# Scale steps of the weights in pairs, statistics of x1 on ScalarE, and down products over three banks in a decoder layer

## The edit

Maxima, scales and reciprocals of the weights are taken for two neighbouring pieces in one instruction. The sum of each x1 tile comes from the accumulator of the DVE instruction that forms it; ScalarE turns it into minus the mean and squares the centred tile with a sum, in place of BN statistics and aggregates. The down products of the slots use banks 5, 6 and 5, and those of the last slot are computed in two halves of 128 columns, in banks 6 and 0, each with a sum and a store of its own. Two banks instead of three take the turned chunks, in rotation. The attention product of the last slot has bank 4 instead of 7. The orders of calls on all engines are new.

```diff
+PAIR_ROWS = [4] * (GATE_UP_PIECES // 2) + [16] * ((NPIECE - GATE_UP_PIECES) // 2)
...
-        PV_BANK = 7
+        PV_BANK = (7, 7, 7, 4)
...
-        TURN_BANK = (3, 4, 6)
+        TURN_BANK = (3, 4)
...
-        DOWN_BANK = 5
+        DOWN_BANK = (5, 6, 5)
+        LAST_BANKS = (6, 0)
...
+            def mean2_of(t):
+                act.wait_ge(x1_made, t + 1)
+                copy(minus_mean2[:, t:t + 1], x1_sum[:, t:t + 1], scale=-1.0 / D).then_inc(mean2_made, 1)
+
+            def squares2_of(t):
+
+                act.wait_ge(mean2_made, t + 1)
+                act.wait_ge(xn_turned, t // 2 + 1)
+                a.activation(nrm[:, t, :], X[:, t, :], ACT.Square, bias=minus_mean2[:, t:t + 1], scale=1.0,
+                             accum_out=x1_squares[:, t:t + 1]).then_inc(x1_squared, 1)
...
                 elif c == 0:
-                    pe.wait_ge(out_ready, s)
...
+                    pe.wait_ge(out_ready, s - 1)
+                    if s == PAIRS - 1:
+                        pe.wait_ge(hy_made, s * NCH + 1)
...
+                else:
+                    for half, bank in enumerate(LAST_BANKS):
+                        for k in h_part_turns(s, c):
+                            last = mm(ps[:, bank, 0:P], hqT[:, s % 2, k * P:(k + 1) * P], wd[:, k * D + half * P:k * D + (half + 1) * P],
+                                      start=(k == 0), stop=(k == KI - 1))
+                        if k == KI - 1:
+                            last.then_inc(down_made, 1)
...
                 v.scalar_tensor_tensor(X[:, t, :], ps[:, (2, 4)[h] + i // 2, (i % 2) * D:(i % 2 + 1) * D],
-                                       col(COL_INV_COUNT + t), X[:, t, :], ALU.mult, ALU.add).then_inc(x1_made, 1)
-
-            def stats2_tile(t):
-                ve.wait_ge(x1_made, t + 1)
-                v.bn_stats(st2[:, t, :], X[:, t, :]).then_inc(stats2, 1)
-
-            def aggregate2(p):
-                ve.wait_ge(stats2, 2 * p + 2)
-                for t in pair_tiles(p):
-                    last = v.bn_aggr(mv2[:, t, :], st2[:, t, :])
-                last.then_inc(mean_var2, 1)
+                                       col(COL_INV_COUNT + t), X[:, t, :], ALU.mult, ALU.add,
+                                       accum_out=x1_sum[:, t:t + 1]).then_inc(x1_made, 1)
...
-            def w_maxima(q):
-                ve.wait_ge(in_raw[q // 4], 16)
-                v.tensor_reduce(piece_maxima(q), in_max_rows(blocks(piece(raw, q)), q), AX.X, ALU.max, apply_absolute_value=True).then_inc(w_maxed, 1)
...
+            def w_maxima(j):
+                ve.wait_ge(in_raw[j // 2], 16)
+                v.tensor_reduce(pair_maxima(j), in_pair_rows(blocks(pair_piece(raw, j)), j), AX.X, ALU.max, apply_absolute_value=True).then_inc(w_maxed, 1)
+
+            def w_scales_of(j):
+                ve.wait_ge(w_maxed, j + 1)
+                v.tensor_scalar(in_pair_rows(pair_scales(2, j), j), pair_maxima(j), TIE_DOWN / FP4_TOP, SCALE_FLOOR, ALU.mult, ALU.max).then_inc(w_scale_made, 1)
+                v.tensor_scalar(in_pair_rows(pair_scales(1, j), j), pair_maxima(j), 1.0 / FP4_TOP, SCALE_FLOOR, ALU.mult, ALU.max).then_inc(w_scale_made, 1)
+
+            def w_inverses(j):
+                ve.wait_ge(w_scale_made, 2 * j + 1)
+                v.reciprocal(pair_scales(3, j), pair_scales(2, j)).then_inc(w_inv, 1)
...
+            def last_half(half):
+                s, c = PAIRS - 1, slice(half * P, (half + 1) * P)
+                ve.wait_ge(down_made, s + 1 + half)
+                v.tensor_tensor(X[:, own(s), c], ps[:, LAST_BANKS[half], 0:P], X[:, own(s), c], ALU.add).then_inc(out_ready, 1)
```

More of the change, by code:

```diff
@@ L162, in decoder_layer @@
         X = sb("X", [P, TILES, D])
-        st1, st2 = (sb(n, [P, TILES, 6]) for n in ("st1", "st2"))
-        mv1, mv2 = (sb(n, [P, TILES, 2]) for n in ("mv1", "mv2"))
+        st1 = sb("st1", [P, TILES, 6])
+        mv1 = sb("mv1", [P, TILES, 2])
+        x1_sum, minus_mean2, x1_squares = (sb(n, [P, TILES]) for n in ("x1_sum", "minus_mean2", "x1_squares"))
         var_eps1 = sb("var_eps1", [P, TILES])
@@ L249, in decoder_layer @@
         y_made, x1_made = (sem(n) for n in ("y_made", "x1_made"))
-        stats2, mean_var2, gate_scaled, hid_made, nrm_made = (
-            sem(n) for n in ("stats2", "mean_var2", "gate_scaled", "hid_made", "nrm_made"))
+        mean2_made, x1_squared, gate_scaled, hid_made, nrm_made = (
+            sem(n) for n in ("mean2_made", "x1_squared", "gate_scaled", "hid_made", "nrm_made"))
         powers_ready, powers_made = sem("powers_ready"), sem("powers_made")
@@ L307, in in_twos, with pair_piece, pair_scales, in_pair_rows @@
             return t.rearrange("p (a b) -> p a b", b=2) if len(t.shape) == 2 else t.rearrange("p (a b) k -> p a b k", b=2)
-        def in_max_rows(t, q):
-            b = 2 if q < GATE_UP_PIECES else 8
+        def pair_piece(t, j):
+            lo, n = PIECES[2 * j]
+            return t[:, lo:lo + 2 * n]
+        def pair_scales(row, j):
+            lo, n = PIECES[2 * j]
+            return w_scales[:, row - 1, lo // QBLOCK:(lo + 2 * n) // QBLOCK]
+        def in_pair_rows(t, j):
+            b = PAIR_ROWS[j]
             return t.rearrange("p (a b) -> p a b", b=b) if len(t.shape) == 2 else t.rearrange("p (a b) k -> p a b k", b=b)
[L313 to L316, removed]
+        def pair_maxima(j):
+            b = PAIR_ROWS[j]
+            n = 2 * PIECES[2 * j][1] // QBLOCK // b * (b + 1)
+            return w_max[:, j * W_MAX_ROOM:j * W_MAX_ROOM + n].rearrange("p (a b) -> p a b", b=b + 1)[:, :, 0:b]
         def own_cols(t, k, h):
@@ L390, in _ @@
             load_raw(2)
-            for s in range(PAIRS):
+            for s in range(PAIRS - 1):
                 sp.wait_ge(out_ready, s + 1)
                 sp.dma_start(d_out[s], X[:, own(s), :]).then_inc(stored, 16)
-            sp.wait_ge(stored, 16 * PAIRS)
+            for half in range(2):
+                c = slice(half * P, (half + 1) * P)
+                sp.wait_ge(out_ready, PAIRS + half)
+                sp.dma_start(d_out[PAIRS - 1][:, c], X[:, own(PAIRS - 1), c]).then_inc(stored, 16)
+            sp.wait_ge(stored, 16 * (PAIRS + 1))
         @block.gpsimd
@@ L546, in _ @@
             masks()
+            zero_rows()
             inverses_low()
@@ L549, in _ @@
             w_scale(1)
+            w_scale(2)
             w_add(0)
             w_subtract(0)
-            w_rescaled(0)
-            w_scale(2)
             w_scale(3)
-            w_scale(4)
             w_add(1)
             w_add(2)
+            w_add(3)
+            gate_weights_low()
+            w_scale(4)
+            w_scale(5)
             w_subtract(1)
-            w_add(3)
             w_subtract(2)
-            w_scale(5)
-            w_scale(6)
-            gate_weights_low()
+            w_subtract(3)
+            w_rescaled(0)
             w_rescaled(1)
-            w_rescaled(2)
             w_add(4)
-            w_subtract(3)
+            w_subtract(4)
             powers_of(0)
             powers_of(1)
-            w_subtract(4)
+            w_rescaled(2)
+            w_rescaled(3)
             powers_of(2)
             values(0)
+            w_scale(6)
+            powers_of(3)
+            w_scale(7)
             values(1)
             values(2)
-            w_rescaled(3)
-            add_hid(0)
-            powers_of(3)
             values(3)
             w_add(5)
+            w_subtract(5)
+            w_rescaled(4)
+            add_hid(0)
+            add_hid(1)
             w_add(6)
-            w_subtract(5)
+            w_scale(8)
             w_subtract(6)
-            w_scale(7)
-            w_scale(8)
+            w_scale(9)
+            add_hid(2)
+            values(4)
+            add_hid(3)
+            values(5)
+            w_scale(10)
             w_add(7)
+            w_add(8)
             w_subtract(7)
[L587 to L591, removed]
             gate_mixed(0)
             x2_slot(0)
-            values(5)
-            add_hid(2)
-            rstd3_slot(0)
+            pad_h()
             w_subtract(8)
-            add_hid(3)
-            w_scale(10)
-            w_scale(11)
             gate_mixed(1)
@@ L603, in _ @@
             values(6)
+            values(7)
+            rstd3_slot(0)
             rstd3_slot(1)
-            values(7)
+            w_scale(11)
             gate_mixed(2)
@@ L855, in h_turned_copy @@
                 turns = h_part_turns(s, c)
-                copy(hqT[:, s % 2, turns.start * P:turns.stop * P],
-                     flat[:, TURN_BANK[c] * 512:TURN_BANK[c] * 512 + len(turns) * P]).then_inc(hqT_copied, 1)
+                bank = TURN_BANK[(s * NCH + c) % 2]
+                copy(hqT[:, s % 2, turns.start * P:turns.stop * P], ps[:, bank, 0:len(turns) * P]).then_inc(hqT_copied, 1)
             normalise1_own(0)
             normalise1_own(1)
+            xn_turned_high(0)
             inner_copy()
-            xn_turned_high(0)
             xn_turned_high(1)
@@ L874, in _ @@
```

(270 more changed lines are left out.)

243 lines of the change are left out of this document (98 added, 145 removed).

## The computation

```python
x = x + L0_attn(layernorm(x))            # cumulative sums over tokens at rank 64, then WO
x = x + L0_xattn(layernorm(x), context)  # causal attention over x and the context, with a gate
x = x + L0_ffn(layernorm(x))             # gate, up, down (256 -> 704 -> 256)

def fp4_linear(x, w):                    # used for gate, up and down
    return einsum(fp4_quant_dequant(x), fp4_quant_dequant(w))

def fp4_quant_dequant(x):                # blocks of 16 along the last dim
    scale = max(max(abs(xb)) / 6.0, 1e-12)
    xn = xb / scale
    return GRID[searchsorted(MID, abs(xn))] * sign(xn) * scale
```

## The kernel as it stood

| What | Value |
|---|---|
| time of the profiled execution | 119.28 us |
| its span, first to last instruction | 117.5 us |
| busy: PE / DVE / POOL / ACT | 99.0 / 97.7 / 92.7 / 72.0 us |
| chain that ended last, by engine | DVE 39%, PE 38%, issue 6%, DMA 6%, POOL 5%, ACT 3% |
| ACT busy in 30 to 40 us, 40 to 50 us | 6.19 us, 6.52 us |
| POOL busy in 40 to 50, 50 to 60, 60 to 70 us | 7.79 us, 9.47 us, 9.92 us |
| granted TensorE clock, all cores | 1.000 |

### One profiled run, no edit

The page is one execution under the profiler, slowest core; times in us unless marked ns, Lnnn a source line. Parts: engine busy times, 40 slices in busy tenths (PEclk is TensorE's granted clock), DMA queues, the critical chain, the costliest instruction groups (busy, mean ns, idle before and its releaser), DMA issues.

```text
span 117.5 us, 2003 instructions; the slowest of 8 cores (116.5 to 117.5 us)
## 1 busy us (share of the span) xinstructions
PE 99.0 (84%) x520; PEld 79.4 (68%) x520; DVE 97.7 (83%) x335; ACT 72.0 (61%) x185; POOL 92.7 (79%) x137
## 2 busy tenths in 40 slices
PE   3008999899999877699999999798969799999991
PEld 0008978447778654688989788585837577898870
DVE  0453699999999999999999999976999999998301
ACT  4022463699967038949995879948589249467220
POOL 6870058798699599799899999899899999997700
DMA  3799999930000000000000000000000000010111
GB/s 75 172 309 212 244 356 343 309 129 0 0 6 0 0 0 0 3 6 0 0 0 0 0 0 0 6 0 0 0 0 6 0 0 0 6 45 0 45 45 45
DMA packets 3370, 6.92 MB, mean 59 GB/s; under 512 B 463, under 2 KB 1948, under 8 KB 3232
## 3 DMA queue, kind: packets, MB, share of 16 engines
q1 hardware_dynamic: 3360, 6.80, 19.6%
HBM read 6.28 MB, written 0.52 MB: 58 GB/s over the span
## 4 chain that ended last, share of the span: by engine, by line
DVE 39%; PE 38%; issue 6%; DMA 6%; POOL 5%; ACT 3%; SPq 1%; DVEq 0%; POOLq 0%; ACTq 0%
PE ps L1264 9%; PE ps L1021 6%; DMA early<-rank_weights 6%; PE ps L1023 5%; PE ps L1022 5%; PE ps L1215 3%; DVE by_rank L1488 3%; DVE early_low L1396 3%; DVE X L1539 2%; DVE nT_low_parts L1396 2%; PE ps L1253 2%; DVE ps L1682 2%; DVE w_max L1645 2%; PE ps L1046 2%; PE ps L1029 2%
## 5 line engine op out<-in xcount | busy, mean ns | idle before, releaser
L495 POOL TENSOR_TENSOR raw<-raw,w_rounder 128x352 f32<-128x352 f32 (+1 forms) x12 | 11.3, 948 | 1.9 <-ACT w_rounder L659 1.8
L1021 PE MATMUL ps<-gate_up_high,early_high 128*128 128x512 f32 (+1 forms) x24 | 9.7, 404 | 2.4 <-DVE early_low L1396 1.6
L1264 PE MATMUL ps<-wd,hqT 128*128 128x256 f32 x48 | 11.2, 382 | 0.2 <-DVE X L1717 0.2
L500 POOL TENSOR_TENSOR raw<-raw,w_rounder 128x352 f32<-128x352 f32 (+1 forms) x12 | 10.5, 876 | 0.2
L490 POOL TENSOR_TENSOR raw<-raw,w_scales 128x352 f32<-128x352 f32 (+1 forms) x12 | 10.0, 848 | 0.6 <-DVE w_scales L1654 0.5
L1264 PEld LDWEIGHTS ps<-wd,hqT 128*128 128x128 f32 x48 | 8.8, 190 | 1.6 <-issue 0.5
L1215 PE MATMUL ps<-V,probT 128*128 128x256 f32 x40 | 9.3, 379 | 0.0
L442 POOL TENSOR_TENSOR rstd<-var_eps,minus_half 128x2 f32<-128x2 f32 x4 | 2.8, 704 | 8.1 <-DVE var_eps L1412 8.0
L1023 PE MATMUL ps<-gate_up_high,early_low 128*128 128x512 f32 (+1 forms) x24 | 9.0, 377 | 0.0
L1022 PE MATMUL ps<-gate_up_low,early_high 128*128 128x512 f32 (+1 forms) x24 | 9.0, 375 | 0.0
L1021 PE MATMUL ps<-nT_high_parts,early_high 128*128 128x512 f32 (+2 forms) x24 | 8.6, 359 | 0.3 <-DVE early_low L1396 0.3
(11 more groups left out here) (182 smaller groups left out, 360.5 us busy)
## 6 DMA issues: line engine op xcount, KB each, us to landing
raw<-ffn_weights SPq DMA_DIRECT2D x2, 704.0 KB, 11.3
early<-attention_weights SPq DMA_DIRECT2D x1, 1024.0 KB, 9.5
raw<-ffn_weights SPq DMA_DIRECT2D x1, 768.0 KB, 12.6
X<-x_tiles SPq DMA_DIRECT2D x2, 256.0 KB, 4.1
early<-wk_wq SPq DMA_DIRECT2D x1, 512.0 KB, 5.3
X<-x_tiles SPq DMA_DIRECT2D x1, 512.0 KB, 9.6
y_tiles<-X SPq DMA_DIRECT2D x4, 128.0 KB, 1.7
early<-winv SPq DMA_DIRECT2D x1, 256.0 KB, 5.2
```

Of the source, the lines that this page charges most:

```text
L495: g.tensor_tensor(r, r, m, ALU.add).then_inc(w_added, 1)
L500: g.tensor_tensor(r, r, m, ALU.subtract).then_inc(w_rounded, 1)
L1021: mm(o, wh, mh, start=start, stop=False, **kw)
L1264: last = mm(ps[:, DOWN_BANK, 0:D], hqT[:, s % 2, k * P:(k + 1) * P], wd[:, k * D:(k + 1) * D], start=(k == 0), stop=(k == KI - 1))
```

## Measured

The kernel now needs 1.5% less time.

The changed kernel takes 117.95 us (median of 4 runs, 117.61 to 118.41) beside 119.95 us of the kernel before on the same chip. The ratio is 0.9846, with a 95% interval of 0.9806 to 0.9886: 1.8 us less. Some executions of a kernel are slow (one of the kernel before took 129.42 us), and no median or ratio here includes them.

What follows compares the result with a forecast made beforehand. Waits were taken to run over DVE from 18 to 48 and 80 to 97 us, then PE; 3.9 - 1.3 - 0.7 - 0.4 = 1.5 us less, 118.4 us, with earlier weights 118.2 us likeliest, range 115.8 to 120.8 us.

Steps and rivals of the forecast that it cites:

- DVE gains 3.9 us: On DVE: statistics moved off and weight steps paired, less a possible accumulator cost, were to save about 3.9 us.
- 3.3 us for the statistics: On DVE: eight BN statistics and eight aggregates go, 2.9 + 0.8 us busy, of which overlap leaves about 3.3 us.
- 1.4 us for pairs: On DVE: six maxima, twelve scale products and six reciprocals saved at 0.05 to 0.07 us each, 1.4 us.
- 0.8 us paid to the accumulator: On DVE: the accumulator in eight x1 products may take back 0.8 us.
- ScalarE fills up, normalisations come later, and this costs 1.3 us: On ScalarE: squares and small means, together 7.9 us, nearly fill 7.3 us idle from 30 to 50 us; 1.3 us charged.
- GpSimd holds back 0.7 us: GpSimd, over 9.4 us busy of every ten from 50 to 70 us, has no less work and holds back 0.7 us.
- The tail costs 0.4 us: At the end: doubled weight loads make the last down product 4.9 us against 2.83 us; net of savings, 0.4 us lost.
- 0.4 and 0.3 us back: In the tail: the spare bank removes a wait of 0.4 us; the smaller last sum and store give back 0.3 us.

## Review

### Why the prediction held in its sum and missed in its terms

The forecast was 118.2 us, some 1.7 us less than before; 117.95 us were measured, 1.8 us less by the ratio. The sum was near by luck, because misses cancelled. The early gain was 2.46 us and not 3.9; attention lost 1.28 us where 2.0 us were charged; the end, charged with 0.4 us, gave 0.58 us; and the gate/up stage, in which the forecast had nothing to speak of, gave 0.44 us.

**Main cause.** The statistics of x1 run on ScalarE beside DVE, in an order of calls rebuilt for it, and this brings turned x1 2.46 us earlier (7.15 us after the first x1 product, before 9.61; medians of the cores). Attention gives 1.28 us of it back, which belongs to the new order of calls and not to the moved work. The new order adds 0.44 us in the gate/up stage (15.58 us in every kernel that has it, 16.02 us before), and the end adds 0.58 us. Order and parts can't be had singly: with the statistics put back on DVE in the new order the kernel took 122.42 us, with the squares on ScalarE in the old order 120.38 us, and with the new order but statistics, single pieces and one bank as before 124.69 us, beside 119.5 us of the kernel before in those runs. The spare banks are needed as much: in the new order with one bank and an undivided last product it took 119.37 us, and the gain was gone.

**DVE gains 3.9 us: mis-sized.** It was made of 3.3 us for the statistics, 1.4 us for pairs, and 0.8 us paid to the accumulator; turned x1 came 2.46 us earlier. The accumulator's read takes 82 ns a tile beside the next product, so the x1 tiles follow one another as closely as before. The pairs were priced per instruction saved. Taken piece by piece again, DVE was busy for 0.7 us more, half of that price, and the kernel took 118.08 us, not to be told from 117.95 us: none of it reached the end.

**ScalarE fills up, normalisations come later, and this costs 1.3 us: not so.** Squares, reads and means took 6.9 us, not 7.9, and held up the first normalisation by only 0.3 us: its shifts were ready at 41.04 us and it started at 41.38. These are lines of the changed kernel's timeline:

```profile
38.81 0.28 ACT L675 ACTIVATE minus_mean<-x_sum 128x1 f32<-128x1 f32 x2
39.02 0.51 ACT L775 ACTIVATE nrm<-X,minus_mean 128x256 f32<-128x256 f32 x1
...
40.72 0.32 DVE L1610 TENSOR_SCALAR shift<-minus_mean,powers 128x1 f32<-128x1 f32 x2
...
40.89 0.49 ACT L775 ACTIVATE nrm<-X,minus_mean 128x256 f32<-128x256 f32 x1
41.29 0.19 ACT L775 ACTIVATION_READ_ACCUMULATOR nrm<-X,minus_mean 128x1 f32 x1
41.38 2.06 ACT L753 ACTIVATE nrm<-X,shift,powers 128x256 f32<-128x256 f32 x4
```

In the kernel before, the same engine had been idle before its first normalisation:

```profile
43.00 1.09 ACT L737 ACTIVATE nrm<-X,shift,powers 128x256 f32<-128x256 f32 x2 [4.78 <-DVE shift L1562]
```

The work moved into a hole of 4.8 us. Attention did lose 1.28 us, the size that was charged, but by another way. Up to the start of ScalarE's last exponential it lost nothing (23.34 us from turned x1, before 23.44); behind it, it took 12.91 us instead of 11.53. With the statistics back on DVE in the new order that last part takes 12.88 us as well, so the loss goes with the order and not with the moved work. The squares alone, in the old order, also lose 1.3 us in attention, but ahead of that exponential (24.66 us) and for another reason, told next.

**GpSimd holds back 0.7 us: the mechanism was another one.** Its work is the same, and its sum stays at 92 us. What the profile shows instead is that DVE and GpSimd hold each other up where DVE reads two inputs from SBUF and GpSimd reads SBUF too. Lines of the changed kernel, from DVE's and GpSimd's timelines:

```profile
60.78 1.09 POOL L486 TENSOR_TENSOR V<-nrm,rows_sb 128x256 f32<-128x256 f32 x1
60.79 0.48 DVE L1453 TENSOR_TENSOR gate_up_low<-w_turned,gate_up_high 128x352 fp32r<-128x352 f32 x1
...
61.88 2.27 DVE L1453 TENSOR_TENSOR gate_up_low<-w_turned,gate_up_high 128x352 fp32r<-128x352 f32 x2
62.63 2.31 POOL L511 TENSOR_TENSOR raw<-raw,w_rounder 128x352 f32<-128x352 f32 x2
```

The first subtraction took 0.48 us, as short as any, and the GpSimd multiplication beside it took 1.09 us in place of 0.73. The next two took 2.27 us beside GpSimd's additions, and those took 2.31 us instead of twice 0.86. DVE's 15 instructions with two SBUF inputs for the weights (this subtraction and the rescaling) took 8.4 us before and 10.8 us after, which returns 2.4 us of what DVE had been spared. With the statistics back on DVE in the new order they took 11.0 us, so this too comes with the order. With the squares alone in the old order, two of them took 1.94 us instead of 1.06 on the chain that ended last: most of the 1.2 us that this kernel lost ahead of the last exponential. How much of the 1.38 us behind it in the changed kernel is of this kind was not tested. The Trainium skill, on its page "SBUF — State Buffer", section "SBUF: two separate sides", says that a DVE instruction with two SBUF inputs and a GpSimd instruction that reads SBUF take a shared port pair as an exclusive lock for the whole instruction. The trace agrees in kind: a rescaling that began on DVE 0.10 us after a GpSimd addition of 0.86 us took 1.14 us instead of 0.53, and ended 0.38 us behind it.

**The tail costs 0.4 us: wrong in sign.** The step that failed was that each pass of the halved product costs at least 0.205 us, because twelve weight loads took 2.46 us. The terms named (2.1 us more for the product, 0.4 and 0.3 us back) make 1.4 us, so some 1.0 us was taken off for the part that runs early, without a row for it. Those loads had only kept pace with products of 256 columns. With 128 columns a pass took 0.12 us, and 24 passes 3.0 us. The trace before had a nearer row: turned chunks of 128 columns, each with its own load, four in 0.44 us on the chain. The Trainium skill, on its page "TensorE: Matmul & The Clock Gate", section "LDWEIGHTS (loading the stationary operand)", gives the columns divided by 1.2 in nanoseconds, an estimate of 107 ns for 128. The trace's pace of 0.12 us a pass is near it. So the doubled loads cost 0.2 us and not 2.1, and the tail became 0.58 us shorter. In the new order the spare banks are worth most: without them, and with the last product whole, the kernel took 119.37 us; with the banks kept and the product whole 117.87 us. In the old order a tail with halves and no wait for the last bank brought 0.6 us (118.8 beside 119.5).

### What to carry to other kernels

Put work on an engine that waits just then, and rebuild the order of calls around it: the same move in the old order made this kernel 0.8 us slower. Two losses of one size need not be one: split the stage further, and look for the loss in the other runs, before a part of the change is blamed. Price a smaller instruction by a row of its own shape, not by a load that had kept pace with a larger one. Measure a gain at several moments on all cores, since 2.5 us at one stage were 1.2 us by the next.

### What the runs showed of the hardware that was not expected

- A DVE subtraction with two SBUF inputs of 352 columns takes 0.48 us at its shortest and over 1.1 us when it falls behind a GpSimd addition in SBUF. Where it ran unhindered beside a GpSimd multiplication, that one took 1.09 us instead of 0.73.
- With PE busy for 0.89 us of 4, the granted clock fell to 0.65 in the next 4 us and was 0.50, the 1.2 GHz level, in the 4 us of full work behind them.
- An accumulator output costs 82 ns on DVE and 189 ns on ScalarE, as an instruction of its own.
